# The relu of every fourth slice of the forward transform's input, moved from GpSimd to VectorE

**Trace summary.** The page is one execution under the profiler, slowest core; times in us unless marked ns, Lnnn a source line. Parts: engine busy times, 40 slices in busy tenths (PEclk is TensorE's granted clock), DMA queues, the critical chain, the costliest instruction groups (busy, mean ns, idle before and its releaser), DMA issues.

```text
span 1665.6 us, 53291 instructions
## 1 busy us (share of the span) xinstructions
PE 1456.1 (87%) x23654; PEld 1096.8 (66%) x23654; DVE 1071.4 (64%) x1695; ACT 903.1 (54%) x1385; POOL 264.5 (16%) x143
## 2 busy tenths in 40 slices
PE   6889998698799995897899967887999889876998
PEld 6768886267587872566787844676878656665444
DVE  1348888664378886663599876734888815653565
ACT  2234335773477776753677768725777602213664
POOL 1010000770000004830100027501000003000000
PEclk9879999799599997897899988997999989676999
DMA  4015667994269999961599999643999991003440
GB/s 145 2 53 210 230 246 281 406 381 160 84 232 370 355 369 381 421 242 48 186 363 382 363 377 411 261 156 128 326 360 382 354 381 54 1 1 100 164 143 25
DMA packets 160144, 397.08 MB, mean 238 GB/s; under 512 B 12657, under 2 KB 15217, under 8 KB 146865
## 3 DMA queue, kind: packets, MB, share of 16 engines
q1 hardware_dynamic: 109232, 293.07, 48.1%
q10 hardware_dynamic: 50688, 100.67, 16.0%
HBM read 266.70 MB, written 127.01 MB: 236 GB/s over the span
## 4 chain that ended last, share of the span: by engine, by line
PE 77%; DVE 8%; DMA 5%; issue 3%; SPq 3%; ACT 2%; POOL 0%; DVEq 0%; ACTq 0%; POOLq 0%
PE bank L732 15%; PE bank L718 14%; PE bank L679 11%; PE bank L742 6%; PE bank L694 6%; PE bank L709 6%; PE bank L789 3%; PE bank L890 3%; PE bank L913 3%; DMA u_scratch<-area_x 3%; SPq L497 2%; DMA area_o<-u_scratch 2%; PE bank L737 2%; PE bank L658 2%; DVE area_pt L1215 2%
## 5 line engine op out<-in xcount | busy, mean ns | idle before, releaser
L718 PEld LDWEIGHTS bank<-gi,area_pt 96*64 96x64 f32 x4096 | 224.2, 138 | 52.2 <-issue 46.2
L718 PE MATMUL bank<-gi,area_pt 96*64 96x128 f32 x4096 | 238.8, 275 | 5.1 <-ACT area_pt L971 4.1
L1156 DVE COPY area_x<-bank 128x288 f32<-128x288 f32 (+1 forms) x128 | 72.1, 572 | 162.8 <-PE bank L679 110.3
L1174 DVE BATCH_NORM_STATS2 stats<-area_x 128x6 f32<-128x512 f32 x256 | 158.8, 679 | 8.5 <-ACT area_x L977 8.0
L1498 POOL COPY area_s<-area_o 128x1728 f32<-128x1728 f32 x28 | 45.5, 1627 | 711.7 <-PE bank L709 400.8
L1174 DVE BATCH_NORM_STATS2 stats<-area_v 128x6 f32<-128x512 f32 x256 | 158.1, 676 | 0.0
L977 ACT ACTIVATE area_x<-bank,wb_now 128x512 f32<-128x512 f32 x160 | 99.4, 684 | 100.6 <-PE bank L742 62.5
L1156 DVE COPY area_pt<-bank 96x384 f32<-96x384 f32 (+1 forms) x192 | 107.3, 594 | 63.3 <-PE bank L718 49.8
L977 ACT ACTIVATE area_v<-bank,wb_now 128x512 f32<-128x512 f32 x128 | 80.9, 683 | 119.4 <-PE bank L742 70.8
L1524 POOL TENSOR_SCALAR area_o<-area_o,scf 128x512 f32<-128x512 f32 x48 | 99.2, 2069 | 266.1 <-DVEq L1274 248.2
L732 PEld LDWEIGHTS bank<-fyi,area_x 64*128 64x128 f32 x2048 | 119.3, 188 | 29.2 <-issue 20.3
(11 more groups left out here) (194 smaller groups left out, 2540.6 us busy)
## 6 DMA issues: line engine op xcount, KB each, us to landing
area_v<-u_scratch SPq DMA_DIRECT2D x100, 1024.0 KB, 9.9
area_o<-u_scratch SPq DMA_DIRECT2D x57, 1024.0 KB, 11.3
area_x<-u_scratch SPq DMA_DIRECT2D x54, 1024.0 KB, 9.2
u_scratch<-area_v ACTq DMA_DIRECT2D x48, 1024.0 KB, 7.6
u_scratch<-area_x ACTq DMA_DIRECT2D x48, 1024.0 KB, 8.7
area_x<-comb_scratch SPq DMA_DIRECT2D x32, 512.0 KB, 5.1
u_scratch<-area_v SPq DMA_DIRECT2D x12, 1024.0 KB, 7.9
u_scratch<-area_x SPq DMA_DIRECT2D x12, 1024.0 KB, 15.4
```

The costliest lines, as they stand in the source:

```text
L718: mm = pe.matmul(ps[cols, k * P:(k + 1) * P], src[:, 4 * n + k, cols], gi[0:96, h * P:(h + 1) * P], start=True, stop=True)
L1156: return dve.tensor_copy(dst, src)
L1174: dve.bn_stats(stats[:, cols], outs(c, g, bq)).then_inc(stat_done, 1)
```

**Old kernel.**

| | us |
|---|---|
| median of three runs | 1670.3 |
| the profiled execution, its own time | 1667.45 |
| its span | 1665.6 |
| TensorE (PE) busy | 1456.1 (87%) |
| VectorE (DVE) busy | 1071.4 (64%) |
| ScalarE (ACT) busy | 903.1 (54%) |
| GpSimd (POOL) busy | 264.5 (16%) |
| of it, the relu's 96 slices, 2069 ns each | about 199 |
| ScalarE's relu slices, 288 of about 0.81 | 209.4 |
| VectorE's transpositions into area_pt, 96 | 102.8 |

**Reference program.**

```python
for i in range(L):                                   # L = 4, v is (64, 32, 64, 64)
    x1 = _fourier_layer(v, W1, W2)                   # rfft2, 12 x 12 modes mixed, irfft2
    x2 = jnp.einsum('bcxy,cd->bdxy', v, w_w[i]) + w_b[i][None, :, None, None]
    v = x1 + x2
    mean = jnp.mean(v, axis=(0, 2, 3), keepdims=True)
    var = jnp.var(v, axis=(0, 2, 3), keepdims=True)
    v = (v - mean) * jax.lax.rsqrt(var + BN_EPS)
    v = v * bn_g[i][None, :, None, None] + bn_b[i][None, :, None, None]
    if i < L - 1:
        v = jax.nn.relu(v)
```

**Patch.** GpSimd's loop over the fourth slice of each quarter is gone. VectorE does the same operation: for the first chunk, all four quarters ahead of the forward transform; for every later chunk, the slice of quarter r of chunk c + 1 right behind the second transposition of quarter r of chunk c. TensorE's xd waits for VectorE's count in place of GpSimd's.

```diff
                 elif kind == "xd":
                     _, c, r, _ = job
                     wait(seg, j, v_act, m * V_ACT + i * 8 + (4 * c + r + 1))
-                    wait(seg, j, v_pool, m * (4 * CHUNKS) + i * 8 + (4 * c + r + 1))
+                    wait(seg, j, v_dve, m * (4 * CHUNKS) + i * 8 + (4 * c + r + 1))
...
+            def relu_forward(m, c, q):
+
+                stop_for(dve, "dve", f_in[c % 2][q], m * (16 * PAIRS) + (c // 2 * 16 + 16))
+                o = 4 * q + 3
+                at = v_fwd[c % 2][:, o * 512:(o + 1) * 512]
+                o += c % 2 * 16
+                dve.tensor_scalar(at, at, scf[:, o:o + 1], scf[:, 2 * C + o:2 * C + o + 1], ALU.mult, ALU.max)\
+                   .then_inc(v_dve, 1)
+
-            def run(seg, base, i=0, n=None):
+            def run(seg, base, i=0, n=None, m=None):
...
                         if job[0] == "xd":
                             turn(i, j, job).then_inc(dve_job, 1)
+                            _, c, r, k = job
+                            if k == 1 and 2 * i + c + 1 < CHUNKS:
+                                relu_forward(m, 2 * i + c + 1, r)
...
             for m in range(LAYERS - 1):
-                run(FWD_FIRST, at_fwd(m))
+                for q in range(4):
+                    relu_forward(m, 0, q)
+                run(FWD_FIRST, at_fwd(m), m=m)
...
-                    run(FWD_PAIR if i else FWD_SECOND, fwd_pair(m, i), i)
+                    run(FWD_PAIR if i else FWD_SECOND, fwd_pair(m, i), i, m=m)
...
             for m in range(LAYERS - 1):
-                stop_for(pool, "pool", sc_ready, m + 1)
-                for c in range(CHUNKS):
-                    for q in range(4):
-                        stop_for(pool, "pool", f_in[c % 2][q], m * (16 * PAIRS) + (c // 2 * 16 + 16))
-                        o = 4 * q + 3
-                        at = v_fwd[c % 2][:, o * 512:(o + 1) * 512]
-                        o += c % 2 * 16
-                        pool.tensor_scalar(at, at, scf[:, o:o + 1], scf[:, 2 * C + o:2 * C + o + 1], ALU.mult, ALU.max)\
-                            .then_inc(v_pool, 1)
                 inverse(m)
```

More of the change, by code:

```diff
@@ L310, in build @@
         f_in = [[sem(f"f_in{p}{q}") for q in range(4)] for p in range(2)]
-        v_pool = sem("v_pool")
+        v_dve = sem("v_dve")
         dc_added = sem("dc_added")
```

**Predicted.** The prediction took a ring of TensorE and VectorE, not GpSimd, to bound the forward transform from the fourth chunk on. Longer rings (1.7 us), a later first yd (0.4), less 0.2, gave 1.9 a transform, 5.7 for three: 1676.0 us, within 1671.5 and 1680.5.

**Effect.** Change in run time: +0.96%.

The kernel with VectorE's slices takes 1685.57 us (median of four runs, 1682.93 to 1687.69), the kernel before 1669.84 us beside it (1667.53 to 1670.43): 1.0096 times as long, 95% interval 1.0078 to 1.0114, or 15.7 us. Forecast were 1676.0 us, at most 1680.5. Every ratio here is one of fast runs alone, not the quotient of the medians, from which it differs by up to 0.0018, and one launch of the kernel before that took 7522 us, beside the last two experiments, is left out.

What follows compares the result with a forecast made beforehand.

Steps and rivals of the forecast that it cites:

- GpSimd's slices bind nothing: Forward transform from the fourth chunk on: nobody waits for GpSimd's slices, 2.07 us each, so removing them brings nothing there.
- the rings of yd, emptying and four transpositions: Forward transform: yd of 7.41 us, VectorE empties banks, four transpositions of about 0.92 us, then the next yd.
- A slice on VectorE takes about 0.48 us: Slice of 512 columns: about 0.48 us, 0.43 once overlapped; chunks 3 to 6 grow by that each, 1.7 us a transform.
- the path: The four transpositions a yd waits for: only the slice behind the second stands among them; the others hide or come after.
- The first yd starts 0.4 us later: First yd: VectorE waits for chunk 3's first quarter, landing at 324.6, inside chunk 2's transpositions; another 0.4 us a transform.
- The gain at the start: Start of the transform: some 0.2 us back, as TensorE waits for ScalarE's three slices instead of GpSimd's one.
- The sum, 5.7 us: All three forward transforms: 1.9 us each, 5.7 us in all, giving 1676.0 us; slower by over 0.2% had chance 0.75.
- The way to a faster kernel: First chunks: earlier transfer releases win a microsecond or two, slice costs only 0.35; about 1668 us; faster by over 0.2%: 0.07.

Runs made afterwards that it cites:

- the last two experiments: The changed kernel with TensorE repeating xd matmuls in its pauses: in the rings alone 1681.39 us (1.0089), among the first three chunks too 1674.11 us (1.0054).

**Why the prediction was wrong.**

The main cause of the outcome: the change put a slice of VectorE's (scale and relu of 512 columns) between the transpositions that TensorE waits for, and behind the longer pauses TensorE's clock stood at 1.2 GHz for part of the transforms over y (the yds, 128 matmuls each) that had run at 2.4, so that they took up to 10.60 us instead of 7.39. The change cost 15.7 us (1669.84 to 1685.57). In the profiles the forward transforms grew by 18.0 us: about 8 of them are waits, about 10 are matmuls at half clock. With TensorE's pauses filled by repeated matmuls, among the first chunks and between the later yds, and VectorE's order left as it was, all yds ran at full clock, the transforms grew by only 5.4 us, and the kernel took 1674.1 us, 1.0054 times the kernel before. With the slice of each next chunk's first quarter moved from behind the second transposition to behind the fourth, it took 1668.2 us, 1.0021 times.

Point by point:

- GpSimd's slices bind nothing in the rings of yd, emptying and four transpositions: right. With the slices left out on every engine the rings stayed at 12.46 us and the kernel still took 1.0019 times as long as before, so there was nothing to win by freeing them.
- A slice on VectorE takes about 0.48 us, and 0.43 lands on the ring: right within a tenth. It measured 0.49 to 0.51, and the ring went from 12.45 to 12.87 us; by the yds' starts each of twelve rings grew by 0.39.
- One of the four slices of a chunk is on the path, the one between the second and the third transposition: right. Moving it alone brought the ring back to 12.5 us.
- The first yd starts 0.4 us later, less 0.2 gained at the start: mis-sized. It started 0.60, 0.42 and 2.24 us later. The 2.24 come from VectorE waiting 1.07 us for a load before it does transpositions that are ready; the forecast took the landing of that load in the first transform (324.6 us) for all three. The trace of the kernel before already showed it late in the third: GpSimd's slice on that quarter started only at 1021.01 us, 0.34 ahead of the yd, and a slice and two transpositions of 2.45 us from there give a yd some 2.1 us late. The gain at the start hardly came: TensorE's last xd ahead of the first yd began 0.07 and 0.36 us earlier and 0.12 us later.
- The sum, 5.7 us: this is the step that failed. Every term was a wait, with all matmuls at their lengths of before (7.41 us for a yd). The first yds took 9.25, 10.60 and 10.13 us instead of 8.05, 7.73 and 7.39, and two later ones 9.02 instead of 7.39: 10.1 us that the sum had no term for. The waits came to 7.9 us (3.3 by late starts, 4.6 by longer rings) where the sum had 5.7, so they alone would have stayed inside the range. The profile before had a warning in it: between the copy that makes the factors of scale and relu ready and the first yds it granted 0.77, 0.61 and 0.67 of full clock, so TensorE was already at 1.2 GHz for a good part of that stretch. After the change it was no lower there (0.76, 0.76 and 0.70); it is the yds behind it that lost.
- The way to a faster kernel (earlier releases of transfers at the start): nothing of the kind, as the same starts of the last xd show. Its time of about 1668 us does not follow from its own terms either: rings at 0.35 us and 0.4 us at the first yd, against one or two microseconds won in each transform, give about 1670 to 1673.

That idle time of TensorE is what costs the clock, and does not merely accompany it, is shown for the first yds by two kernels on one chip that differ only in repeated matmuls among the first three chunks: without them the first yds took 10.58, 9.58 and 9.30 us and the kernel 1681.4, with them 7.39 each and 1674.1. That VectorE's slice ahead of the first yd brings such slowness about is seen over all profiles: the nine first yds with that slice (of chunk 3's first quarter) ahead of their transpositions, and nothing filled ahead of them, took 9.75 us on average (one of them 7.39), the twelve without it 7.87 (one of them 9.40).

For the yds of the rings the evidence is thinner. With a slice among the four transpositions, slow yds stood twice among twelve rings in the changed kernel's profile and twice with VectorE's slices for chunks 4 to 7 alone; there were none with the rings filled (two kernels), none with the slice moved and none with VectorE's slices for chunks 0 to 3 alone. With no slice anywhere one yd of the rings took 7.84. The time of the kernel with the rings alone filled, 1.0089 times the kernel before, does not differ clearly from the 1.0096 of the change.

The Trainium skill, on the page "TensorE: Matmul & The Clock Gate" in "Part 1: The HAM clock gate", says that "the default state is throttled, and activity releases the throttle". The filled kernels agree: extra matmuls that compute nothing new made the others faster (first yds of 7.39 us in place of 9.30 to 10.58).

What stays open: the first yds are uneven. With no slice anywhere one of them took 9.40 us without a pause ahead of it, with VectorE's slices for chunks 0 to 3 alone one took 7.39 behind a pause of 1.43 us, and with the slice moved one took 8.05. So the pause right ahead of a yd does not settle its clock, and a single profile does not give the clock's price to the microsecond. Why the load of chunk 3's first quarter comes later in the third transform, before the change as after it, is not known either.

**What to carry to other kernels.**

When work moves to another engine, its place in that engine's queue matters more than its length: a slice of half a microsecond, two places later and so behind the last transposition that TensorE waits for, was worth 12 us here. Where the profile shows a granted clock below 1.00 around a stage, price a new pause there twice, as a wait and as matmuls at half clock: the same 128 matmuls took 7.39 us at full clock and up to 10.60 with much of them at 1.2 GHz. In a queue that runs in order, as VectorE's does here, an operation that waits for a load should not stand ahead of one whose data is ready; and whether the load is in time has to be read for each repetition of a stage, since it was late in only one of three.

**What the runs showed of the hardware that was not expected.**

Pauses that differ by some half a microsecond went with different clocks. In the rings before the change TensorE waited 0.34 to 0.54 us before a yd and kept full clock in all twelve; with 0.84 to 0.92 us after it, two of twelve yds ran partly at half clock and took 9.02 us. Another pause of 0.8 us stood in each ring in both kernels. Repeated matmuls among the first chunks more than paid for themselves: with them there and in the rings the kernel took 1674.1 us, with them in the rings alone 1681.4 on the same chip (1.0054 and 1.0089 times the kernel before; the changed kernel without any 1.0096). In the rings alone they neither cost nor won a time that the runs can tell. VectorE's transpositions and ScalarE's slices kept their lengths when GpSimd's work was gone (1.07 and 1.08 us for a transposition into area_pt, 0.81 for ScalarE's slices in both).
